# Six blocks of the second tile's mixer placed ahead of the first FFN, with new lags

### Which function is being tuned?

```python
zxbcdt = u @ W_in.T                        # D_MODEL 512 -> z 1024, xBC 1280, dt 16
xBC = silu(causal_conv4(xBC) + conv_b)     # x 1024, B 128, C 128
dt = softplus(dt + dt_bias); A = -exp(A_log)
dA_cs = cumsum(dt * A)                     # within a chunk
L = exp(where(mask, diff(dA_cs), -inf))
y_diag = ((C B^T) * L * dt) x
state = state * chunk_decay + (decay_last * dt * B)^T x
y = y_diag + (C state) * exp(dA_cs) + Dp * x
yg = y * silu(z); y = yg * rsqrt(mean(yg^2) + eps) * norm_w
x = layernorm(u + y @ W_out.T)
wu, wg, wd = ternary_quant(W_up), ternary_quant(W_gate), ternary_quant(W_down)
x = layernorm(x + (silu(x @ wu.T) * (x @ wg.T)) @ wd.T)   # 512 -> 2048 -> 512
```

### What does the change do?

The first six steps of the second tile's mixer are handed to `phase2` of the first tile, as they are for all later tiles, and the second tile's mixer beside the first FFN begins with the seventh. All three tables are set anew: `LAG` (every tile), `LAG0` (the start, now with entries for single steps such as `conv_0`), and `WARM` (of its keys the kernel reads `wsum`, `tr`, `y_state`, `new_state` and `y_chunk`).

```diff
--- before.py
+++ after.py
@@ -361,15 +361,14 @@
         PLAN += interleave(mixer(0)[XT + 1:], inw[16:], ffw[:5])
         PLAN += masks(0)
         PLAN += interleave(outw, ffw[5:11])
-        PLAN += phase2(0, [], [], ffw[11:])
+        PLAN += phase2(0, [], mixer(1)[:EARLY], ffw[11:])
         PLAN += [("ffw_end",)]
         for t in range(1, NT):
             if t + 1 < NT:
                 PLAN.append(("load_uT", t + 1))
             ffn = ffn_first(t - 1)
-            began = EARLY if t > 1 else 0
-            PLAN.append(("mix", t, began))
-            PLAN += interleave(mixer(t)[began + 1:], ffn[:-4])
+            PLAN.append(("mix", t, EARLY))
+            PLAN += interleave(mixer(t)[EARLY + 1:], ffn[:-4])
             PLAN += masks(t)
             PLAN += phase2(t, ffn[-4:], mixer(t + 1)[:EARLY] if t + 1 < NT else [], [])
         PLAN += ffn_first(NT - 1)
@@ -382,33 +381,44 @@
         LENGTH = dict(xp=2.6, tr=0.5, dt_first=0.9, cs=0.9, dec=0.2, up=3.45, down=3.45, ffn_last=3.45, gate=2.6, cb=0.2, decay=1.75,
                       y_state=1.75, new_state=1.75, y_chunk=1.75, project=5.2)
         LAG = {
-            "ALL": dict(cb=4.5, decay=-1.1, down=0.5, dt_first=-0.6, dt_second=1.4, ffn_last=1.1,
-                ffn_store=0.6, gate=1.7, load_uT=23.6, new_state=-2.8, res=-2.6, rms_scale=0.1, scale_z=-10.3,
-                silu=-0.3, tr=4.3, turn_x1=0.5, u_scale=0.3, u_split=1.2, xdt=-0.2),
-            "PE": dict(cb=1.1, cs=0.4, dec=-5.2, decay=-1.8, down=1.1, dt_first=-2.6, ffn_last=-1.4,
-                gate=-1.3, new_state=0.4, project=-1.3, tr=-2.1, turn_x1=6.5, turn_y=-0.1, u_scale=-1.3, up=0.2,
-                y_chunk=-4.1, y_state=-2.8),
-            "DVE": dict(cb=0.4, cs=1.5, cs_split=5.8, dec=1.3, decay=-0.5, dt_first=1.6, dt_second=6.5,
-                project=4.5, scale_z=-4.5, silu=0.4, turn_y=2.0, u_scale=1.9, u_split=0.9, up=2.6, xdt=-1.7,
-                y_chunk=-3.2, y_state=-2.1),
-            "ACT": dict(conv=3.3, cs_split=1.7, dec=0.6, decay=-0.1, dt_first=0.4, ffn_store=3.9, rms=-0.8,
-                rms_scale=3.9, tr=0.5, turn_x1=0.3, turn_y=-14.3, u_split=2.5, up=1.3, xp=2.0),
-            "POOL": dict(ffn_last=2.2, new_state=0.8, rms=-0.5, skip=0.1, xs=-7.2),
-            "SP": dict(ffn_store=-4.2, load_uT=-19.5, res=-1.0, turn_x1=1.1, turn_y=-3.3),
+            "ALL": dict(cb=4.5, cs=-1.1, dec=-6.4, decay=-1.1, down=2.7, dt_first=-0.6, ffn_last=1.1,
+                ffn_store=1.2, gate=1.7, load_uT=23.6, new_state=-2.8, res=1.6, rms_scale=0.1, scale_z=-10.3,
+                silu=-0.3, skip=-1.5, tr=4.3, turn_x1=0.5, u_scale=0.3, u_split=1.2, xdt=-0.6, xp=-0.2),
+            "PE": dict(cb=1.1, cs=0.4, dec=-7.7, decay=-1.8, down=1.1, dt_first=-4.0, ffn_last=-1.4,
+                gate=-1.3, new_state=-1.4, project=-0.7, tr=-2.1, turn_x1=0.3, turn_y=-0.7, u_scale=-1.3,
+                up=0.2, y_chunk=-4.1, y_state=-2.8),
+            "DVE": dict(cb=0.4, cs=4.9, cs_split=1.5, dec=2.2, decay=-0.5, dt_first=1.6, dt_second=6.4,
+                gate=-0.5, new_state=1.3, project=4.9, scale_z=-4.4, silu=0.4, tr=12.9, turn_y=2.0, u_scale=2.2,
+                u_split=0.3, up=1.4, xdt=-1.7, y_chunk=-3.1, y_state=-2.1),
+            "ACT": dict(conv=3.4, cs_split=-0.1, dec=-0.9, decay=-0.1, dt_first=0.8, ffn_store=3.8,
+                rms=-1.3, rms_scale=3.9, tr=0.5, turn_x1=0.6, turn_y=4.0, u_split=2.1, up=1.3, xp=2.9),
+            "POOL": dict(ffn_last=2.3, new_state=0.8, rms=-3.2, skip=-0.3, xs=-8.3),
+            "SP": dict(ffn_store=-4.2, load_uT=-16.9, res=-4.6, tr=-3.4, turn_x1=-8.6),
         }
         LAG0 = {
-            "ALL": dict(cb=0.2, dt_first=2.4, dt_second=0.2, ffw1_abs=0.8, ffw2_abs=-1.6, ffw2_round=-0.1,
-                gate=2.5, inz=-0.5, new_state=5.7, project_1=1.3, scale_z=0.2, u_scale=0.7, xs=-0.7),
-            "PE": dict(cb=0.2, dec=-0.3, decay=-1.0, dt_first=-7.7, ffw0_round=-0.5, ffw2_abs=14.1,
-                ffw2_round=2.2, inx=16.3, new_state=-0.8, outw=0.1, tr=-0.4, y_chunk=0.4, y_state=-3.1),
-            "DVE": dict(conv=-1.6, decay=-2.1, dt_second=-1.1, ffw1_abs=-4.1, ffw2_abs=4.6, ffw2_round=-0.1,
-                inx=1.4, inz=0.2, new_state=-2.1, scale_z=1.3, u_scale=1.8, u_split=-0.1, xdt=-2.3,
-                y_chunk=-1.0, y_state=-1.9),
-            "ACT": dict(conv=0.1, decay=-0.7, dt_first=-2.5, ffw1_abs=0.2, tr=0.6, u_split=-3.2, xp=2.0),
-            "POOL": dict(new_state=-0.5, project=0.9, skip=-4.5, xs=-2.3),
-            "SP": dict(ffn_store=1.2, ffw0_abs=-20.0, load_uT=0.7, outw=2.7, res=1.9, turn_y=3.6),
+            "ALL": dict(cb=0.7, cb_1=-0.3, conv_0=1.9, conv_1=0.7, conv_6=-2.4, cs=0.8, dec=1.0,
+                decay_1=0.1, decay_2=2.2, dt_first=2.4, dt_second=0.2, ffn_store=4.1, ffw1_abs=0.8,
+                ffw1_round=0.3, ffw2_abs=-1.6, ffw2_round=-0.1, gate=2.5, gate_1=-0.4, gate_3=0.4, inx=-0.1,
+                inz=-0.5, load_uT=1.8, new_state=5.7, new_state_3=3.7, project_0=1.9, project_2=2.8, rms=-0.5,
+                rms_scale_1=0.6, scale_z=4.1, silu_3=2.2, silu_6=-1.0, tr_0=-1.8, tr_1=-5.5, tr_3=-1.1,
+                tr_4=-0.5, u_scale=0.9, u_split=2.6, x1_norm_1=0.2, x1_norm_3=-0.1, xp_8=-0.4, xs=-0.7,
+                y_chunk_0=-0.4, y_chunk_1=-0.2, y_chunk_2=0.2, y_chunk_3=0.6, y_state=-2.0, y_state_0=2.3,
+                y_state_1=0.1, y_state_3=-0.1),
+            "PE": dict(cb=0.2, cs=-1.4, dec=-2.5, decay=-0.8, dt_first=-7.7, ffw0_round=0.2, ffw1_abs=-4.5,
+                ffw1_round=-0.2, ffw2_abs=-7.0, ffw2_round=-1.4, gate=0.1, inx=38.3, new_state=-0.8, outw=0.2,
+                project=0.1, turn_x1=12.6, y_chunk=0.4, y_state=-2.7),
+            "DVE": dict(conv=-1.7, decay=-1.7, dt_first=0.1, dt_second=-0.3, ffw0_abs=-19.3, ffw1_abs=-11.5,
+                ffw1_round=-0.2, ffw2_abs=6.1, ffw2_round=0.2, inx=1.6, inz=-0.1, new_state=-0.5, scale_z=-5.1,
+                silu=-0.2, tr=-13.5, turn_x1=0.9, u_scale=2.4, u_split=-0.2, xdt=-2.3, y_chunk=0.7),
+            "ACT": dict(conv=0.1, cs=-0.7, decay=-0.7, dt_first=-1.5, ffw0_abs=-0.1, ffw1_round=-1.8,
+                ffw2_abs=2.7, ffw2_round=2.4, inx=2.0, inz=0.2, rms=-1.2, rms_scale=-0.7, tr=0.6, turn_y=-9.2,
+                u_split=-1.5, x1_norm=-1.8, xp=2.0),
+            "POOL": dict(new_state=-9.5, project=10.4, rms=2.1, skip=3.5, xs=0.4),
+            "SP": dict(cs_split=-6.0, ffn_store=-0.6, ffw0_abs=-20.1, ffw0_round=0.1, ffw1_abs=-17.3,
+                ffw1_round=-7.3, ffw2_abs=0.9, ffw2_round=19.3, inx=20.4, inz=-32.9, load_uT=-5.6, outw=-4.0,
+                res=-12.8, tr=-1.7, turn_x1=20.6, turn_y=-1.6),
         }
-        WARM = {'wsum': 1, 'tr': 9, 'y_state': 0, 'new_state': 0, 'y_chunk': 0, 'turn_y': 0, 'turn_x1': 3}
+        WARM = {'wsum': 3, 'tr': 0, 'y_state': 0, 'new_state': 0, 'y_chunk': 7, 'turn_y': 7, 'turn_x1': 10}
         START, LATER = ("ffw", "inw", "outw"), ("up", "up_end", "down", "ffn_last", "ffn_store")
         due, clock = [], 0.0
         for step in PLAN:
```

### What does the profiler show before the change?

The page is one execution under the profiler, slowest core; times in us unless marked ns, Lnnn a source line. Parts: engine busy times, 40 slices in busy tenths (PEclk is TensorE's granted clock), DMA queues, the critical chain, the costliest instruction groups (busy, mean ns, idle before and its releaser), DMA issues.

```text
span 1699.2 us, 21494 instructions
## 1 busy us (share of the span) xinstructions
PE 1573.6 (93%) x7994; PEld 814.3 (48%) x7994; DVE 1185.9 (70%) x2019; ACT 703.3 (41%) x1095; POOL 392.9 (23%) x415
## 2 busy tenths in 40 slices
PE   4947789999999999999999999999999999999798
PEld 2724435455444554445444554445544554445343
DVE  5766747687867787586875778676875778666444
ACT  5685534334533345234533345333543245332222
POOL 1013400045001530045100540035200450035200
PEclk9968799999999999999999999999999999999899
DMA  7134120012200221012200221002200120002200
GB/s 262 50 113 130 31 50 1 14 33 56 51 14 7 51 50 32 14 25 56 57 2 13 50 51 38 14 19 57 60 4 14 44 55 15 14 8 62 44 1 25
DMA packets 126983, 71.59 MB, mean 42 GB/s; under 512 B 108960, under 2 KB 109472, under 8 KB 125856
## 3 DMA queue, kind: packets, MB, share of 16 engines
q1 hardware_dynamic: 126880, 70.23, 15.9%
HBM read 36.26 MB, written 8.39 MB: 26 GB/s over the span
## 4 chain that ended last, share of the span: by engine, by line
PE 73%; DVE 13%; ACT 4%; issue 4%; DMA 1%; POOL 0%; DVEq 0%; ACTq 0%; POOLq 0%; SPq 0%
PE psF L709 23%; PE psM L553 15%; PE psF L718 10%; PE psM L698 7%; PE psM L687 6%; PE psF L698 3%; PE psM L677 2%; PE psM L666 2%; PE psM L606 1%; DVE work L1076 1%; PE psF L655 1%; ACT hid L1313 1%; DVE work L1082 1%; DVE work L930 1%; DVE work L1044 1%
## 5 line engine op out<-in xcount | busy, mean ns | idle before, releaser
L709 PE MATMUL psF<-x1T,Wup 128*128 128x512 f16 x1024 | 243.7, 381 | 14.3 <-DMA x1T<-x 8.5
L709 PE MATMUL psF<-x1T,Wgate 128*128 128x512 f16 x1024 | 243.2, 381 | 0.0
L718 PE MATMUL psF<-Wdown,hid 128*128 128x512 fp8e4 x1024 | 229.9, 379 | 1.5 <-DVE hid L1086 1.5
L553 PE MATMUL psM<-uTs,Win 128*128 128x512 f16 x960 | 219.8, 384 | 12.4 <-DVE Win L821 7.3
L553 PE MATMUL psM<-Win,uTs 128*128 128x512 f16 (+1 forms) x1152 | 193.5, 316 | 10.4 <-ACT xtok L1238 10.4
L1386 POOL TENSOR_TENSOR work<-xtok,dts 128x1024 f32<-128x1024 f32 x28 | 53.3, 1903 | 631.2 <-ACT xtok L1238 631.2
L1086 DVE TENSOR_TENSOR hid<-work,hid 128x512 f16<-128x512 f32 x128 | 98.1, 766 | 140.6 <-ACT hid L1313 140.6
L930 DVE SCALAR_TENSOR_TENSOR work<-work,cw 128x512 f32<-128x512 f32 x240 | 179.8, 749 | 5.7
L1322 ACT ACTIVATE work<-psF,wsc 128x512 f32<-128x512 f32 x128 | 88.0, 687 | 199.7 <-PE psF L709 199.6
L709 PEld LDWEIGHTS psF<-x1T,Wup 128*128 128x128 fp8e4 x1024 | 99.9, 98 | 127.7 <-DMA x1T<-x 9.0
L709 PEld LDWEIGHTS psF<-x1T,Wgate 128*128 128x128 fp8e4 x1024 | 100.7, 98 | 122.0 <-issue 2.2
(11 more groups left out here) (193 smaller groups left out, 2250.1 us busy)
## 6 DMA issues: line engine op xcount, KB each, us to landing
uTf<-in_uT SPq DMA_DIRECT2D x8, 1024.0 KB, 5.6
res<-in_u SPq DMA_DIRECT2D x32, 256.0 KB, 3.2
out_y<-x SPq DMA_DIRECT2D x32, 256.0 KB, 2.0
hid<-in_W_inT SPq DMA_DIRECT2D x4, 512.0 KB, 8.3
work<-in_W_inT SPq DMA_DIRECT2D x1, 2048.0 KB, 9.4
hid<-in_W_upT SPq DMA_DIRECT2D x2, 1024.0 KB, 7.1
hid<-in_W_gateT SPq DMA_DIRECT2D x2, 1024.0 KB, 5.4
hid<-in_W_downT SPq DMA_DIRECT2D x2, 1024.0 KB, 5.3
```

The lines of the kernel that those rows point to most:

```text
L553: i = mm(bank, w if channels_out else x, x if channels_out else w, start=(kd == 0 and wi == ui), stop=(kd == KD - 1 and wi == 1))
L709: ins = mm(bank[:, :], Wm[:, kd, e * P:(e + 1) * P], x1T[:, i, kd, :], start=(kd == 0 and i == 0), stop=(kd == KD - 1 and i == 1))
L718: ins = mm(bank[:, :], hid[:, i, n, c * P:(c + 1) * P], Wdown[:, h * EH + n, :], start=(n == 0 and i == 0), stop=(n == EH - 1 and i == 1))
```

### What were the times without the change?

| | before |
|---|---|
| median of 3 runs | 1701.46 us (1698.78 to 1705.42) |
| the profiled execution's own time | 1700.41 us |
| its span | 1699.2 us |
| TensorE (PE) busy | 1573.6 us, 93% |
| VectorE (DVE) busy | 1185.9 us, 70% |
| ScalarE (ACT) busy | 703.3 us, 41% |
| GpSimd (POOL) busy | 392.9 us, 23% |
| PE busy, 0 to 250 us | 173.4 us |
| PE busy, 250 to 325 us | 74.6 us |
| PE busy, 600 to 1600 us | 972.8 us |
| mean granted TensorE clock | 0.971 of full speed |

### Did it help?

The kernel now needs 2.4% less time.

The kernel after takes 1663.7 us (median of 4 runs, 1662.78 to 1664.78), the kernel before 1703.44 us beside it: a ratio of 0.9763, interval 0.9746 to 0.9779, or 39.7 us. The spans of the two profiled executions are 1661.6 and 1699.2 us, 37.6 us apart. Lines of the kernel after stand 10 higher in the file (L709 of before is L719).

What follows compares the result with a forecast made beforehand. TensorE was taken to set the pace once the first FFN runs, but not before it. From 1701.5 us, 10.7 gain, 1 loss and 1 gain for lags and warming matmuls gave about 1691 us, range 1680 to 1702 us.

Steps and rivals of the forecast that it cites:

- The placement: Stretch ending the first SSM: four new mixer blocks, about 10.7 us of TensorE work, leave the first FFN; gain 10.7 us.
- 7.7 us of filled holes: TensorE waits filled by moved blocks: 4.36 us before the last output projection, 3.33 us before the first up projection.
- 2 us for a clock kept up over the output projections: End of first SSM: filled holes keep TensorE's clock up over matmuls that took 8.24 and 7.04 us; gain 2 us.
- 1 us in the second tile's SSM: Its start, 2.2 us idle at 350 to 375 us: decay chain ready earlier with the mixer ahead; gain 1 us.
- 1 us of loss: Before the first up projection: the mixer's ScalarE and VectorE work gets between norm and transpose, costing 1 us.
- The failed step: Start and all later tiles: new lags and warming matmuls together put at 1 us of gain, sign not readable.
- My strongest rival: Mixer convolutions delay first up projection's chain 5 us, lags cost six later tiles 1 us each, holes half filled; about 1709 us.

### Why was the prediction wrong?

The main cause of the 39.7 us is three gains that add up, of which I priced one and put the other two at 1 us together. Measured apart against the kernel before on the same chip: moving the six blocks alone gives 13.2 us (1705.13 to 1691.88), the start's new lag table and warming counts alone 15.0 us (1690.18), and the new lags of the later tiles 10.9 us on top of the moved blocks (1691.88 to 1681.0). Their sum is 39.1 us. Taken back one at a time out of the kernel after, the start's lag table costs 16 us by the ratios (0.9858 against 0.9763) and the lags of the later tiles 13 us (0.9841). Each ratio is known to about 4 us, so the three are of like size and none can be called the largest.

**The placement: right mechanism, about the right size.** I had 10.7 us of gain from it (7.7 us of filled holes, 2 us for a clock kept up over the output projections, 1 us in the second tile's SSM) less 1 us of loss, 9.7 us. Measured with the blocks moved alone, it is 8.9 us between the profiles and 13.2 us between the medians (interval 8 to 16 us). I counted four moved blocks, 10.7 us of TensorE; six blocks, the dt projection and three transposes moved, and TensorE's busy time from the first up projection to the next decay fell from 99.50 to 81.53 us, 18.0 us. The start got 9.2 us longer by it. From the first decay to the first up projection TensorE's idle time fell from 27.0 to 19.8 us: 7.2 us, near the 7.7 of the two holes. Its busy time there rose by 16.9 us for 18.0 us of moved work, so the clock gave back 1 us and not 2. The last two output projections did go from 8.24 and 7.04 us to 5.34 each, but other matmuls of the stretch got slower, such as the first output projection, from 5.34 to 7.12 us.

**The second tile's SSM: no gain.** I had 1 us for an earlier decay chain there. From its first decay to the next up projection it took 112.17 us before and 112.15 us after.

**The failed step: the new lags and warming matmuls, put "at 1 us to the good, since I can't read their sign from rows".** That term was 26 us in the measured kernels (15.0 us for the start's tables, 10.9 us for the lags of the later tiles), and the range reached down only to 1680 us. Part of it could be read from the profile before: from the first decay to the first up projection TensorE was idle for 27 us of 123.66 (114.91 to 238.57 us, 96.67 busy), 19 us more than the placement's two holes. With the start's tables alone the idle time there fell to 19.7 us, with the blocks moved alone to 19.8, and in the kernel after it is 12.2. The two gains add up because they remove different waits: with the start's tables alone 3.6 us ahead of the last output projection and 4.8 us ahead of the first up projection are still there.

One thing that the start's order changes can be seen in the last chunk of the first SSM. ScalarE has the decay exponentials (four activations out of `psF`), the rounded weights (`Wdown`) and the split of the next input (`uTs`) to do there. With the start's old lag table put back into the kernel after (ScalarE and VectorE timelines) the exponentials come last and VectorE, whose next work feeds TensorE, waits:

```profile
185.44 2.00 ACT L1196 ACTIVATE Wdown<-fst,wsc 128x2048 fp8e4<-128x2048 f32 x1 [7.32 <-DVE fst L859]
...
188.29 2.00 ACT L1196 ACTIVATE Wdown<-work,wsc 128x2048 fp8e4<-128x2048 f32 x1 [0.27 <-DVE work L859]
191.44 2.19 ACT L1131 ACTIVATE uTs<-uTf,sc 128x1024 f16<-128x1024 f32 x2 [1.15 <-PE psM L552]
193.53 2.04 ACT L1277 ACTIVATE work<-psF 128x512 f32<-128x512 f32 x4
```

```profile
194.21 2.50 DVE L998 TENSOR_TENSOR work<-work,CBm 128x512 f32<-128x512 f32 x4 [4.22 <-ACT work L1277]
```

In the kernel after (its line numbers are 11 higher) they come before the second rounding and the split, and VectorE's product with the mask follows without a wait:

```profile
176.37 2.00 ACT L1207 ACTIVATE Wdown<-fst,wsc 128x2048 fp8e4<-128x2048 f32 x1 [6.35 <-DVE fst L870]
...
179.46 2.05 ACT L1288 ACTIVATE work<-psF 128x512 f32<-128x512 f32 x4
181.36 2.03 ACT L1207 ACTIVATE Wdown<-work,wsc 128x2048 fp8e4<-128x2048 f32 x1
...
185.05 2.21 ACT L1142 ACTIVATE uTs<-uTf,sc 128x1024 f16<-128x1024 f32 x2
```

```profile
180.97 2.48 DVE L1009 TENSOR_TENSOR work<-work,CBm 128x512 f32<-128x512 f32 x4
```

The exponentials thus end 14 us earlier (181.5 against 195.6 us). Only 5 us of that are this exchange: the first rounding already begins 9.1 us earlier in the kernel after (176.37 against 185.44 us), a lead gathered before, 1.4 us of it ahead of the first decay. The first up projection keeps 12 us (230.62 against 242.85 us). No run isolates the exchange, and which entries of the table gave the rest stays open.

**Warming matmuls.** Giving them little was not what failed. With the blocks moved and the new lags of the later tiles, but the start's old lag table, the old counts gave a ratio of 0.9866 and the new ones 0.9858; without the 28 in the first SSM the finished kernel took 1659.94 us (0.9754 against 0.9763). The medians resolve neither, though between the first pair's profiles the new counts bring the first up projection 5.8 us earlier. The Trainium skill, page "Perfetto Trace Analysis", section "Identifying the Most-Contended Engine", warns that the busy share of matmuls is a poor measure of how near TensorE is to its limit, because pipelined matmuls look smaller in a trace. Here it misleads for another reason, matmuls that do no work of the layer: from the first decay to the first up projection TensorE was busy for 108.47 us of 120.69 with the 28 and for 105.11 of 119.74 without.

**The later tiles.** From the second FFN on the kernel after is 11.0 us shorter. Per tile the new lags of the later tiles take away TensorE's waits beside the FFN: windows of the third tile's mixer with the second's FFN, before and after,

```profile
450.62:532.74 82.12, 81.53 (x398) 39.52 (x396) 53.52 (x98) 32.36 (x55) 3.76 (x2) 1.00 0.06 18
```

```profile
423.97:505.17 81.20, 81.20 (x399) 39.45 (x396) 53.35 (x98) 32.42 (x55) 3.76 (x2) 1.00 0.06 18
```

The idle part was two waits for VectorE (TensorE's waits in the kernel before, same stretch):

```profile
PE psF L709 <- DVE work L1076: 0.4, 1, 0.4
PE psF L718 <- DVE hid L1086: 0.2, 1, 0.2
```

0.92 us in each of six such stretches is about 5.5 us. Most of the other half of the 11.0 us goes with the clock, told in the last section: two drops fewer of 1.7 us each, and the span of the last but one FFN, where the clock granted was 0.98 and is 0.99, went from 181.14 to 178.39 us. My strongest rival, in which these lags would cost 1 us in each of six later tiles, had the sign wrong.

### What carries over to other kernels?

When a diff sets an order anew together with a structural move, price the order by itself: add up TensorE's idle time in the stretch it governs (27 us in the first SSM here) and look for an engine that does deferrable work ahead of a step that the critical chain waits for (5 us in the last chunk here). In a stretch where TensorE waits for VectorE, 28 extra matmuls raised the granted clock from 0.93 to 0.96 and not the speed. Work moved out of a full stage is gained only as far as its new place has room: here the first FFN got 17.8 us shorter and the start 9.2 us longer.

### What did the runs show of the hardware?

A wait of TensorE of the same length, in the same place of a tile, sometimes drops the clock and sometimes not. In the kernel before, fourth tile (timeline, TensorE):

```profile
751.61 0.39 PE L655 MATMUL psF<-heads_to,cs_from 128*128 128x512 f16 x1 [2.21 <-DVE x L1102]
751.83 4.44 PE L553 MATMUL psM<-Win,uTs 128*128 128x512 f16 x12
```

and the same place in the kernel after:

```profile
723.11 0.39 PE L665 MATMUL psF<-heads_to,cs_from 128*128 128x512 f16 x1 [2.22 <-DVE x L1112]
723.33 2.75 PE L563 MATMUL psM<-Win,uTs 128*128 128x512 f16 x12
```

In the first the granted clock in the next microseconds was the lower of the two levels, 1.2 GHz (windows of the kernel before):

```profile
753.00:754.00 1.00, 1.00 (x3) 0.30 (x2) 1.00 (x2) 0.00 (x0) 0.92 (x2) 0.50 1.16 215
```

Such a drop costs a tile 1.7 us (195.06 against 193.37 us for the same work in the kernel after). The Trainium skill, page "TensorE: Matmul & The Clock Gate", section "HAM oscillation — how this bites in real kernels", tells of a kernel whose waits between bursts of matmuls let the clock fall every time, and where this is paid at each. The trace agrees that a fall comes behind a wait and is paid, but here not every time: the length of the wait before it (2.21 and 2.22 us) does not decide whether it comes. Among the six spans from the first FFN's first up projection to the seventh's, the two profiled kernels that have the placement and the old later lags show 3 and 4 drops, and the four with the placement and the new ones 1, 1, 2 and 0. Why the new lags have fewer is not settled by these runs.
